# Moving the first value product and two softmax normalisations in a decoder's self-attention

**Profile.** The page is one execution under the profiler, slowest core; times in us unless marked ns, Lnnn a source line. Parts: engine busy times, 40 slices in busy tenths (PEclk is TensorE's granted clock), DMA queues, the critical chain, the costliest instruction groups (busy, mean ns, idle before and its releaser), DMA issues.

```text
span 436.3 us, 8960 instructions
## 1 busy us (share of the span) xinstructions
PE 413.4 (95%) x3125; PEld 296.9 (68%) x3126; DVE 243.3 (56%) x724; ACT 193.8 (44%) x580; POOL 51.0 (12%) x77
## 2 busy tenths in 40 slices
PE   8999999999999988999999999999989998999992
PEld 7767879778796765766776676767665474656661
DVE  1275765747556546666665676767762552244442
ACT  1164363343625536677666666767663101111110
POOL 4010010110101001000010101010100045212222
PEclk9999999999999999999999999999999999999998
DMA  8998000000000014040404131900000013122211
GB/s 248 373 382 236 19 2 2 0 2 2 1 2 0 2 37 145 2 181 16 167 16 167 52 131 46 390 37 2 2 2 2 1 50 108 49 62 69 62 42 33
DMA packets 15242, 34.22 MB, mean 78 GB/s; under 512 B 2382, under 2 KB 9151, under 8 KB 13921
## 3 DMA queue, kind: packets, MB, share of 16 engines
q1 hardware_dynamic: 13952, 30.70, 20.3%
q0 software_dynamic: 1104, 2.76, 1.8%
q10 hardware_dynamic: 144, 0.23, 0.2%
HBM read 27.24 MB, written 6.70 MB: 78 GB/s over the span
## 4 chain that ended last, share of the span: by engine, by line
PE 68%; issue 23%; DVE 4%; ACT 1%; SPq 1%; DMA 0%; POOLq 0%; POOL 0%; DVEq 0%; ACTq 0%
PE bank L434 11%; PE bank L635 7%; PE bank L448 7%; PE bank L504 6%; PE bank L617 4%; PE bank L880 4%; PE bank L856 4%; PE bank L532 3%; PE bank L862 3%; PE bank L465 3%; PE bank L491 3%; PE bank L526 3%; PE bank L651 3%; PE bank L477 3%; PE bank L801 1%
## 5 line engine op out<-in xcount | busy, mean ns | idle before, releaser
L1232 DVE CUSTOM_DVE_ANT_0 p<-bank,mask 112x375 f32<-112x375 f32 x128 | 62.7, 546 | 39.2 <-PE bank L617 39.2
L996 ACT ACTIVATE p<-p,nm 112x375 f32<-112x375 f32 x128 | 74.8, 609 | 5.9 <-DVE nm L1232 5.9
L635 PEld LDWEIGHTS bank<-ident,p 112*125 112x125 f32 x384 | 48.9, 187 | 22.8 <-issue 13.7
L1003 ACT ACTIVATE pT<-bank 125x336 f32<-125x336 f32 x96 | 42.9, 447 | 46.0 <-PE bank L635 46.0
L635 PE MATMUL bank<-ident,p 112*125 112x112 f32 x384 | 58.8, 286 | 0.9
L434 PE MATMUL bank<-x2T,arena 128*128 128x224 f32 x256 | 53.9, 359 | 0.0
L939 ACT ACTIVATE p<-bank,nm 112x112 f32<-112x112 f32 x128 | 43.6, 366 | 18.3 <-DVE nm L1106 18.3
L434 PEld LDWEIGHTS bank<-x2T,arena 128*128 128x128 f32 x256 | 47.3, 193 | 0.7 <-DMA x2T<-in_xT 0.6
L349 POOL TENSOR_TENSOR rstd<-veps,minus_half 128x1 f32<-128x1 f32 x14 | 7.7, 549 | 292.6 <-DVE veps L1132 292.6
L1106 DVE TENSOR_REDUCE nm<-bank 112x4 f32<-112x448 f32 x32 | 19.2, 620 | 24.1 <-PE bank L465 24.1
L1099 DVE TENSOR_SCALAR arena<-bank 128x448 f32<-128x448 f32 x32 | 19.9, 623 | 22.0 <-PE bank L434 22.0
(11 more groups left out here) (140 smaller groups left out, 596.2 us busy)
## 6 DMA issues: line engine op xcount, KB each, us to landing
arena<-in_ug SPq DMA_DIRECT2D x8, 1024.0 KB, 5.8
arena<-in_dn SPq DMA_DIRECT2D x8, 512.0 KB, 6.7
mid<-in_ctxT SPq DMA_DIRECT2D x8, 375.0 KB, 3.1
slots_s<-blank SPq DMA_DIRECT2D x14, 128.5 KB, 3.6
arena<-in_wqk SPq DMA_DIRECT2D x7, 256.0 KB, 5.7
slots_x<-blank SPq DMA_DIRECT2D x14, 128.0 KB, 6.6
p<-slots_s SPq DMA_DIRECT2D x9, 128.5 KB, 2.0
kT<-slots_x SPq DMA_DIRECT2D x9, 128.0 KB
```

The source lines that it names most:

```text
L635: mm = pe.transpose(PE_T2[r][0:SK, t * S:(t + 1) * S], p2[i % RING][:, t * SK:(t + 1) * SK], ident[0:S, 0:S])
L996: act.activation(p2[i % RING], p2[i % RING], ACT.Exp, bias=nm2[:, i % H:i % H + 1], scale=-1.0).then_inc(exp2, 1)
L1003: act.activation(pT2[0:SK, i % RING], PE_T2[r][0:SK, 0:KT * S].rearrange("p (k n) -> p k n", k=KT), ACT.Copy).then_inc(pt2_act, 1)
L1232: v.tensor_tensor_reduce(p2[i % RING], PE_S2[r][0:S, 0:S2], bias[:], 1.0, 3e38, ALU.add, ALU.min, accum_out=nm2[:, i % H:i % H + 1]).then_ ...
```

**Starting point.**

- time, median of 3: 437.94 us
- profiled execution: 438.09 us, span 436.3 us
- TensorE (PE) busy: 413.4 us, 95% of the span
- VectorE (DVE) busy: 243.3 us, 56%
- ScalarE (ACT) busy: 193.8 us, 44%
- granted TensorE clock, 30 to 195 us: 1.00
- PE, DVE, ACT busy in 90 to 105 us: 15.00, 9.55, 7.63 us
- PE, DVE, ACT busy in 150 to 165 us: 12.20, 7.73, 4.78 us

**Task.**

```python
def attn(x, w_qkv, w_out, b_out):            # x (8, 112, 256), 16 heads of 64
    q, k, v = split(x @ w_qkv, 3)            # each (8, 16, 112, 64)
    attn = softmax(einsum('bhid,bhjd->bhij', q, k) / 8)
    out = einsum('bhij,bhjd->bhid', attn, v) # then back to (8, 112, 1024)
    return out @ w_out + b_out

x = layernorm(x + attn(x, w_qkv, w_out, b_out))
x = layernorm(x + cross_attention(x, ctx, mask, Wq, bq, Wk, bk, Wv, bv, Wo, bo))
x = layernorm(x + moe(x, up, gate, down, router, w_up_s, w_gate_s, w_down_s))
```

**Modification.** On TensorE, `value1(0)` moves from the end of the batch to the place between `between1(b, 3)` and `turn(2)`. On VectorE, `normalise(2)` moves behind the evacuation of the first lent bank (`evac_qk(8 + 4b)`, or `evac_v` in batch 7) and `ln1_b`; `normalise(3)` moves behind the evacuation of the second one (`evac_qk(9 + 4b)`, or `evac_q` in batch 7). Nothing is added or removed, and no wait changes.

```diff
@@ TensorE, self-attention, batch b @@
                 turn(1, b)
                 between1(b, 3)
+                value1(0, b)
                 turn(2, b)
                 between1(b, 4)
                 turn(3, b)
                 between1(b, 5)
-                value1(0, b)
                 value1(1, b)
@@ VectorE, self-attention, batch b @@
                 evac_pt(0, b)
-                normalise(2, b)
                 if b >= 2:
                     ln1_b(b - 2)
                 if b < B - 2:
                     evac_qk(8 + 4 * b)
                 if b == B - 1:
                     evac_v(2, 0, PE_J1[0])
+                normalise(2, b)
                 evac_pt(1, b)
-                normalise(3, b)
                 if b < B - 2:
                     evac_qk(9 + 4 * b)
                 if b == B - 1:
                     evac_q(0, PE_J1[1])
+                normalise(3, b)
                 evac_pt(2, b)
```

**Estimate beforehand.** The prediction took TensorE to set the pace in the self-attention, and added about 1.6 us of new waits in batches 2 to 5 to 437.94 us, which makes 439.5 us, with a range of 438.2 to 440.4.

**After the run.** New time over old: 1.0069, so slower.

The kernel became slower: 440.59 us (median of 6 runs, 440.20 to 441.60) against 437.85 us (6 runs, 437.15 to 438.09), a ratio of 1.0069 with a 95% interval of 1.0057 to 1.0082. That is 2.74 us where 1.6 us were forecast.

A forecast was written before the change was run, and what follows sets the result against it.

The forecast's parts named there:

- TensorE's work stands back to back: In self-attention TensorE sets the pace; in batch 4 the next transpose starts at 103.47, as the second Q/K product ends.
- the later normalisation of group 2 makes VectorE's copy of group 1's transposed weights (`evac_pt(1)`) late: In batches 2 to 5 value1(0) waits for evac_pt(1) behind normalise(2): 0.4 us new idle time, about 1.6 us in all.
- batches 0 and 1 lose nothing: In batches 0 and 1 VectorE lags behind TensorE, so its new order only fills other time.
- batch 6 loses nothing: Batch 6 has no evacuation of the kind that delays the copy in batches 2 to 5.
- batch 7 gains nothing: In batch 7 normalise(3) delays turn(3) and the last copy; the output projection starts at about 161.0, as before.
- its two waits: Batch 7's idle time: 0.62 us before turn(3), 1.05 us before the output projection; giving back both belongs to the 436.3 us case.

**Why the direction was right and the size was not.**

**The main cause.** The change takes apart two value products that used to run one behind the other (`value1(0)` and `value1(1)`, the products with V of the first and the second pair of groups, sixteen matmuls each). Their matmuls have 112x64 weights, half of the columns of a projection's 128x128; transposes (112x112) and projections use nearly the full array. Each further group of value matmuls between such work cost about 0.28 us: 0.09 to get into it, 0.15 to get out (sixteen matmuls took 0.92 us alone, and thirty-two together 1.69, which leaves 0.77 for the first sixteen) and 0.04 in the transposes behind. With `value1(0)` moved early and VectorE left as it was, the kernel took 439.61 us instead of 437.56, a loss of 2.05 us beside the whole change's 2.74, although the copy that `value1(0)` needs had ended 0.58 us before it started. Moved by only one product, it cost 2.51 us, as a projection behind the group loses 0.09 us and not 0.04; cut into two early groups, 4.13 us. Cutting transposes and projections into as many more pieces, in six of the eight batches, cost nothing that can be told (437.84 against 437.56 us).

**That TensorE's work stands back to back, so that only a new wait can cost time: this step failed.** The forecast counted waits and took TensorE's own time as fixed under a new order. It is not: eight batches of 0.28 us are 2.24 us, a term that the sum lacked. A part of it could be read in the trace before: a Q/K product took 1.62 us to a value product and 1.53 to a transpose, and the weight loads of a transpose group began 0.19 us ahead of its matmuls, those of a value group together with them. The 0.15 us to get out could not be read there, where the value products of a batch always stood together. The Trainium skill has a rule that fits, in "TensorEngine Tiling (Array Packing)", Key Properties: "Changing tiling mode (not just tile) drains the TensorE". The 0.15 us to get out of a group, and the full-array split that cost nothing, agree with it, if the value products run in a tiling mode of their own, which no row shows. The Trainium skill's page "TensorE: Matmul & The Clock Gate", section "Part 2: What happens when you issue a matmul", says that weight loads can be pulled ahead of matmuls still running; by this trace that is so among full-array groups (0.19 us ahead at the transposes), and not at the edges of a value group. That the halved column range is the property that matters, rather than another one of these products, was not isolated by a run. One rival to a drain stands open as well: inside a long group a value matmul takes 48 ns, a transpose, which streams the same 112 columns through, 95 ns, and the kernel sends neighbouring value matmuls to the two halves of a bank's partitions in turn. If two of them overlap, a group may lose its 0.15 us where that overlap ends.

**That the later normalisation of group 2 makes VectorE's copy of group 1's transposed weights (`evac_pt(1)`) late, by 0.4 us in each of batches 2 to 5: right in mechanism, 0.15 us in size.** VectorE's order came out as forecast, with the copy ending 1.72 us after the start of the product meant to cover it. With the later normalisations alone, and both value products left at the end of the batch, the transposes that wait for this copy came 0.33 us later in batch 4 and the kernel took 440.39 instead of 437.56 us. In the whole change `value1(0)` stands there. It started 1.62 us after that product even where nothing was waited for, and here 0.05 us after the copy, not 0.15: 1.77 - 1.62 = 0.15 us, 0.6 us in all instead of 1.6. The two costs fall on the same moment, and in batches 0 and 1 `value1(0)` fills the time in which the later normalisations alone make TensorE wait, so the halves of the change, 2.05 and 2.83 us, add to more than the whole.

**That batches 0 and 1 lose nothing: wrong.** They pay the 0.28 us as well, and in batch 1 TensorE waits 0.34 us for the exponentials, since VectorE builds the mask in time that `value1(0)` used to cover. The argument that VectorE's new order only fills other time there holds for the whole change, but not for that order alone, which cost 0.35 and 0.36 us in these batches. In the profiled execution batch 0 lost 0.72 us, 0.44 more than its 0.28. A normalisation on VectorE and two GpSimd additions overlap there. Before, VectorE began first, by 0.07 us, and its multiplication took 0.62 us; after, GpSimd had begun 0.85 us earlier, and the multiplication took 1.06 us. The timelines, before:

```profile
27.42 0.62 DVE L1114 TENSOR_TENSOR p<-p,rc 112x448 f32<-112x448 f32 x1
27.49 1.84 POOL L354 TENSOR_TENSOR xb<-xres,rows 128x256 f32<-128x256 f32 x2 [22.20 <-DMA wx<-in_wo]
```

and after:

```profile
26.52 1.43 POOL L354 TENSOR_TENSOR xb<-xres,rows 128x256 f32<-128x256 f32 x2 [21.23 <-DMA wx<-in_wo]
...
27.37 1.06 DVE L1114 TENSOR_TENSOR p<-p,rc 112x448 f32<-112x448 f32 x1
```

GpSimd starts when a weight transfer lands, between 26.52 and 27.54 us in the profiles of this case. Where it began before VectorE's multiplication, that took 0.69 to 1.06 us, with `value1(0)` moved and without. That this coincidence accounts for most of the rest between the profiles (3.4 us) and the medians (2.74 us) is a reading, not tested.

**That batch 6 loses nothing: wrong by the same term.** It went from 16.87 to 17.15 us.

**That batch 7 gains nothing: nearly right.** It became 0.15 us shorter, its own 0.28 us included, so about 0.43 us was won, against the 1.67 us that its two waits held. ScalarE was free in time, but VectorE's copies for groups 2 and 3 came later, behind the later normalisation of group 3, and a 0.50 us wait before the last value product took much of it.

Together: 8 x 0.28 + 4 x 0.15 + 0.34 - 0.43 = 2.75 us, where 2.74 were measured. So close a fit is partly luck: these terms are read from two profiled executions, whose eight batches differ by 3.26 us, 2.82 without the 0.44 of batch 0. That the forecast of 439.5 us came as near as 1.1 us is luck too: it made its wait 1.0 us too long, which stood in for a part of the 2.24 us that it lacked.

**What to carry to other kernels.**

On a TensorE that is always busy the order of the work can have a price of its own. Here it paid to keep the products with 64 columns of weights together. Read from the trace what the step from one kind of group to the next takes, start to start, with no wait in it, before one is moved. When two engines' orders change together, a new wait and a new edge cost can fall on the same moment, so the parts are not to be added. Work at the end of a stage may be cover for another engine's serial chain; see what the chain waits behind once the cover is gone.

**What was not expected of the hardware.**

- The same matmuls took different TensorE time by their neighbours: sixteen value matmuls with 112x64 weights 0.77 us from start to start ahead of others of their kind (1.69 - 0.92) and 0.92 us ahead of scores, transposes or a projection, with all of it reported as busy time.
- Such a matmul took 48 ns inside a long group (0.77 us for sixteen), a transpose, which streams the same 112 columns through, 95 ns (0.38 us for four).
- TensorE started a value group 0.05 us after VectorE's copy ended (105.91 after 105.86, in the whole change), and a transpose group 0.14 us after one ended (105.02 after 104.88, with the later normalisations alone).
